# One transformer block, fp32 in split parts: the order of loads and first work of the front end

### What is the reference?

```python
mod = jax.nn.silu(c) @ ada_w.T + ada_b
shift_msa, scale_msa, gate_msa, shift_mlp, scale_mlp, gate_mlp = jnp.split(mod, 6, axis=1)
h = _modulate(_layernorm(x), shift_msa, scale_msa)       # h * (1 + scale) + shift
x = x + gate_msa[:, None, :] * _attention(h, padding_mask, qkv_w, qkv_b, proj_w, proj_b)
h = _modulate(_layernorm(x), shift_mlp, scale_mlp)
h = jax.nn.gelu(h @ fc1_w.T + fc1_b, approximate=True) @ fc2_w.T + fc2_b
x = x + gate_mlp[:, None, :] * h
```

### What does the change do?

- The first modulation chunk is loaded ahead of x, the mask next, x in two halves with a semaphore each, the second modulation chunk ahead of the QKV weights. ScalarE writes the mask rows before it waits for the variances, and loads the square root's table after them.
- The gate rows (modulation chunks 2 and 5) are no longer computed ahead of the first scores but as fillers of query tiles 0 to 3 and 28 to 31 of step 0; the projections' fillers move four tiles later. Chunk 5 gets another place, and chunks 3 and 4 are loaded in step 1.
- The next step's Q/K weights are waited for by the first Q filler and not by the first score. Step 1's weights are loaded between K's stack copies, and VectorE splits them at query tile 2.
- The gates are stored and reloaded at the end of step 0's loads; the bias sums on GpSimd (`start_sums`) in step 0 wait for the last statistics.

```diff
@@ -88,7 +88,10 @@
             if n:
                 pieces.insert(len(pieces) - 2, ("proj", index, 0))
         slots = list(enumerate(pieces))
-        if n:
+        if n == 0:
+            slots = [(KT + t, piece) for t, piece in slots]
+            slots += [(row * (TILES - KT) + k, ("row", row, k)) for row in range(2) for k in range(KT)]
+        else:
             slots += [(TILES + 2 * (tt - len(groups)), ("proj", tt, 0)) for tt in range(len(groups), TT)]
     at, due = {}, {}
     for t, (what, i, part) in sorted(slots):
@@ -101,6 +104,8 @@
 
     if n is None:
         return i % 2
+    if what == "row":
+        return 1 - i
     if n == G - 1:
         return 0 if what == "ada" else 1
     return (i + 1) % 2 if what == "proj" and i < 6 else i % 2
@@ -268,6 +273,7 @@
         mod_step = sem("mod_step")
         gates_stored = sem("gates_stored")
 
+        x_first = sem("x_first")
         x_loaded = sem("x_loaded")
         mask_loaded = sem("mask_loaded")
         mask_rows = sem("mask_rows")
@@ -363,7 +369,7 @@
 
         def ada(i):
 
-            return ada_late[:, i - 3] if i in (3, 4) else ada_w[:, {0: 0, 1: 1, 2: 2, 5: 3}[i]]
+            return ada_late[:, {3: 0, 4: 1, 5: 0}[i]] if i > 2 else ada_w[:, i]
 
         def stacks(n):
 
@@ -440,11 +446,12 @@
             sp.dma_start(ada_bias[:, :], ada_bt).then_inc(small_loaded, 16)
             sp.dma_start(gate_bias[:, :], ada_bg.broadcast_to((B, 2 * C))).then_inc(small_loaded, 16)
             sp.dma_start(row2[0:B, :], proj_b[0].broadcast_to((B, C))).then_inc(small_loaded, 16)
-            sp.dma_start(x_next[:, :, :], row_block(x, 0)).then_inc(x_loaded, 16)
             sp.dma_start(ada(0), ada_wt[0]).then_inc(ada_loaded[0], 16)
+            sp.dma_start(mask_u8[:, :], mask[0:1].broadcast_to((P, S))).then_inc(mask_loaded, 16)
+            sp.dma_start(x_next[:, 0:TT // 2, :], row_block(x, 0)[:, 0:TT // 2, :]).then_inc(x_first, 16)
+            sp.dma_start(x_next[:, TT // 2:TT, :], row_block(x, 0)[:, TT // 2:TT, :]).then_inc(x_loaded, 16)
+            sp.dma_start(ada(1), ada_wt[1]).then_inc(ada_loaded[1], 16)
             sp.dma_start(qkv_in[:, :], at(wqkv, 0)).then_inc(wqkv_loaded, 16)
-            sp.dma_start(ada(1), ada_wt[1]).then_inc(ada_loaded[1], 16)
-            sp.dma_start(mask_u8[:, :], mask[0:1].broadcast_to((P, S))).then_inc(mask_loaded, 16)
             for i in (2, 5):
                 sp.dma_start(ada(i), ada_wt[i]).then_inc(ada_loaded[i], 16)
 
@@ -463,10 +470,12 @@
                 for h in range(HG):
                     stack_rows(q_lo, stacks(n)[0], 2, h, q_loaded)
 
-            def stack_k(n):
+            def stack_k(n, weights=None):
 
                 sp.wait_ge(k_hi_ready, n + 1)
                 for h in range(HG):
+                    if weights is not None and h == 2:
+                        load_wqkv(weights)
                     stack_rows(k_hi, stacks(n)[1], 0, h, k_loaded)
                     stack_rows(k_hi, stacks(n)[1], 2, h, k_loaded)
                     if h == 0:
@@ -515,25 +524,20 @@
             def lone_step(n, ln1):
                 if n == 0:
                     stack_q(0)
-                    stack_k(0)
-                    load_wqkv(1)
+                    stack_k(0, 1)
                     sp.dma_start(attn_acc[:, :, :], row_block(x, 0)).then_inc(acc_loaded, 16)
                     sp.wait_ge(even_low[0], TT // 2)
                     sp.wait_ge(odd_low[0], TT // 2)
                     sp.dma_start(x_next[:, :, :], row_block(x, 1)).then_inc(x_loaded, 16)
-                    for i in (3, 4):
-                        sp.dma_start(ada(i), ada_wt[i]).then_inc(ada_loaded[i], 16)
                     sp.dma_start(w_proj[:, :], at(wproj, 0)).then_inc(wproj_loaded, 16)
-                    sp.wait_ge(ada_done, 4)
+                    sp.wait_ge(ada_done, 3)
                     sp.wait_ge(mask_rows, 2)
                     sp.dma_start(alt_k[STACK:STACK + 3, :, :].bitcast(F32), k_st[STACK:STACK + 3, :, :].bitcast(F32)).then_inc(alt_primed, 16)
                     sp.dma_start(alt_q[MASK_ROW:MASK_ROW + 1, :, :].bitcast(F32), q_st[MASK_ROW:MASK_ROW + 1, :, :].bitcast(F32)).then_inc(alt_primed, 16)
-                    sp.wait_ge(gates_ready, 3)
-                    sp.dma_start(gate_dram, gate_rows[:, :]).then_inc(gates_stored, 16)
-                    sp.dma_start(bias_dram, gate_bias[:, 0:C]).then_inc(gates_stored, 16)
-                    sp.wait_ge(gates_stored, 32)
-                    load_gate(0)
-                    load_bias(0)
+                if n == 1:
+                    sp.wait_ge(ada_done, 4)
+                    for i in (3, 4):
+                        sp.dma_start(ada(i), ada_wt[i]).then_inc(ada_loaded[i], 16)
                 if n < G - 1:
                     stack_q(n + 1)
                     stack_k(n + 1)
@@ -543,6 +547,13 @@
                 late_rows_and_denominators(n)
                 if n < G - 1:
                     load_wqkv(n + 2)
+                if n == 0:
+                    sp.wait_ge(gates_ready, 3)
+                    sp.dma_start(gate_dram, gate_rows[:, :]).then_inc(gates_stored, 16)
+                    sp.dma_start(bias_dram, gate_bias[:, 0:C]).then_inc(gates_stored, 16)
+                    sp.wait_ge(gates_stored, 32)
+                    load_gate(0)
+                    load_bias(0)
                 if n > 0:
                     load_wproj(n, n)
                     load_gate(0)
@@ -698,6 +709,8 @@
 
             def start_sums(b):
 
+                if known(b, 0):
+                    pool.wait_ge(stat_ready, 3)
                 pool.wait_ge(acc_loaded, 16 * (b + 1))
                 pool.wait_ge(bias_loaded, 16 * (b + 1))
                 for t in range(TT):
@@ -733,6 +746,10 @@
                     qk_weights_low(1)
                     v_weights_low(1)
                 if m is None and n < G - 1:
+                    if n == 0:
+                        for h in range(HG):
+                            pool.wait_ge(q_loaded[h], 16 * 3)
+                            pool.wait_ge(k_loaded[h], 16 * 3)
                     pool.wait_ge(q_full_ready, HALVES * (n + 2))
                     nc.gpsimd.tensor_copy(q_hi[:, :], qf[:, :]).then_inc(q_hi_ready, 1)
                     q_low(n + 1)
@@ -897,9 +914,10 @@
                 nc.scalar.activation(k_st[MASK_ROW:MASK_ROW + 1, :, :], row, ACT.Copy, scale=NEG, bias=-NEG).then_inc(mask_rows, 1)
                 nc.scalar.activation(q_st[MASK_ROW:MASK_ROW + 1, :, :], row, ACT.Copy).then_inc(mask_rows, 1)
 
+            set_mask_rows(0)
             act.wait_ge(consts_ready, 2)
+            nc.scalar.activation(table_warm[:, :], eps_col[:, 0:1], ACT.Sqrt)
             standard_deviation(0, 0)
-            set_mask_rows(0)
             even_high(0, 0, range(0, TT, 2))
 
             def lone_start(n, ln1):
@@ -950,8 +968,6 @@
 
                     for what, half in due.get(t, ()):
                         if what == "v" and more:
-                            if known(n, 0) and half == 0:
-                                act.wait_ge(gates_stored, 32)
                             v_out(n + 1, half, tail_half(None if m is not None else n, what, half))
 
                 for t in range(TILES):
@@ -1020,7 +1036,7 @@
                 dve.wait_ge(mod_step, 2 * which + 2)
 
             def gate_row(row):
-                nc.vector.tensor_tensor(gate_rows[:, row * C:(row + 1) * C], tail_place(row)[0:B, :],
+                nc.vector.tensor_tensor(gate_rows[:, row * C:(row + 1) * C], tail_place(1 - row)[0:B, :],
                                         gate_bias[:, row * C:(row + 1) * C], ALU.add).then_inc(gates_ready, 1)
 
             def gated_bias_row():
@@ -1038,8 +1054,13 @@
 
             def variance1(b):
 
-                dve.wait_ge(x_loaded, 16 * b + 16)
+                if known(b, 0):
+                    dve.wait_ge(x_first, 16)
+                else:
+                    dve.wait_ge(x_loaded, 16 * b + 16)
                 for t in range(TT):
+                    if known(b, 0) and t == TT // 2:
+                        dve.wait_ge(x_loaded, 16)
                     last = nc.vector.bn_stats(bn6[:, t, :], x_next[:, t, :])
                 last.then_inc(norm_step, 1)
                 dve.wait_ge(norm_step, 3 * b + 1)
@@ -1197,13 +1218,6 @@
                     mask_q_or_k(n, 1)
                     dve.wait_ge(v_t, 1)
                     nc.vector.tensor_copy(v_tok[:, :, :].rearrange("p t c -> p (t c)"), pair[V_PAIR][:, :]).then_inc(v_ready, 1)
-                    dve.wait_ge(ada_done, 3)
-                    gate_row(0)
-                    gated_bias_row()
-                    dve.wait_ge(ada_done, 4)
-                    gate_row(1)
-                    qk_weights_high(1)
-                    v_weights_high(1)
                 elif m is None and ln1 is not None:
                     pick_mod(0, ln1)
                     dve.wait_ge(mod_ready[0], ln1 + 1)
@@ -1271,6 +1285,11 @@
```

(22 more changed lines are left out.)

### Where does the old version spend its time?

The page is one execution under the profiler, slowest core; times in us unless marked ns, Lnnn a source line. Parts: engine busy times, 40 slices in busy tenths (PEclk is TensorE's granted clock), DMA queues, the critical chain, the costliest instruction groups (busy, mean ns, idle before and its releaser), DMA issues.

```text
span 2167.0 us, 25764 instructions
## 1 busy us (share of the span) xinstructions
PE 2037.8 (94%) x9184; PEld 1325.6 (61%) x9184; DVE 1179.3 (54%) x1684; ACT 1502.7 (69%) x2209; POOL 481.2 (22%) x377
## 2 busy tenths in 40 slices
PE   6888998999999999999999999999999999998999
PEld 6535445466575757657475665746667474665887
DVE  5748557367372646747455383826728263564224
ACT  3578787868577685868758486877858677587332
POOL 2301110033211203063030212243221210333120
PEclk9979999899999999999999999999999999999999
DMA  4802120251401304144130303218030220403111
GB/s 160 238 17 64 40 68 1 70 156 59 114 20 35 88 21 119 51 107 156 60 102 22 101 21 68 81 55 229 21 87 17 57 65 21 131 21 102 59 39 58
DMA packets 65115, 162.52 MB, mean 75 GB/s; under 512 B 9413, under 2 KB 11989, under 8 KB 62199
## 3 DMA queue, kind: packets, MB, share of 16 engines
q1 hardware_dynamic: 65018, 161.26, 26.0%
HBM read 94.99 MB, written 14.70 MB: 51 GB/s over the span
## 4 chain that ended last, share of the span: by engine, by line
PE 71%; DVE 14%; ACT 8%; issue 4%; SPq 2%; DMA 1%; POOL 0%; DVEq 0%; ACTq 0%
PE pair L1683 13%; PE tail L1597 12%; PE tail L1444 9%; DVE neg_max L1287 8%; PE tail L1401 7%; PE pair L1401 7%; PE pair L1669 6%; PE pair L1424 6%; PE pair L1444 4%; ACT pair L963 4%; PE pair L1469 3%; ACT probs L980 2%; SPq L453 1%; DVE attn_acc L1172 1%; PE pair L1385 1%
## 5 line engine op out<-in xcount | busy, mean ns | idle before, releaser
L963 ACT ACTIVATE pair<-pair,neg_max 128x1024 f32<-128x1024 f32 x512 | 557.5, 1089 | 121.6 <-DVE neg_max L1287 119.7
L1287 DVE TENSOR_REDUCE neg_max<-pair 128x1 f32<-128x1024 f32 x512 | 604.9, 1219 | 48.3 <-PE pair L1669 46.5
L980 ACT ACTIVATE probs<-pair 128x1024 f32<-128x1024 f32 x512 | 494.8, 1022 | 87.2 <-PE pair L1683 53.4
L1669 PE MATMUL pair<-k_st,q_st 97*128 97x512 f32 x896 | 298.6, 418 | 39.2 <-ACT pair L963 31.4
L1683 PE MATMUL pair<-q_st,k_st 99*128 99x512 f32 x896 | 281.9, 427 | 17.2 <-ACT probs L980 11.0
L1683 PEld LDWEIGHTS pair<-q_st,k_st 99*128 99x128 f32 x896 | 151.3, 190 | 206.9 <-ACT probs L980 138.3
L1597 PE MATMUL tail<-probs,v_tok 128*32 128x512 f32 x2048 | 272.1, 609 | 2.3 <-ACT probs L980 2.3
L661 POOL TENSOR_TENSOR w_lo<-w_in,w_hi 128x512 fp32r<-128x512 f32 x128 | 162.4, 1288 | 476.7 <-ACT w_hi L870 289.7
L1669 PEld LDWEIGHTS pair<-k_st,q_st 97*128 97x128 f32 x896 | 161.6, 193 | 117.6 <-ACT pair L963 76.7
L676 POOL TENSOR_TENSOR qkv_lo<-qkv_in,qkv_hi 128x512 fp32r<-128x512 f32 x48 | 61.6, 1302 | 762.6 <-DVE qkv_hi L1126 621.9
L1329 DVE TENSOR_TENSOR attn_ch<-tail,den_bc 128x512 f32<-128x512 f32 x32 | 22.1, 692 | 335.2 <-PE tail L1597 334.5
(11 more groups left out here) (152 smaller groups left out, 3264.9 us busy)
## 6 DMA issues: line engine op xcount, KB each, us to landing
w_in<-in_wfc SPq DMA_DIRECT2D x16, 1026.0 KB, 5.0
w_in<-in_wfc SPq DMA_DIRECT2D x64, 256.0 KB, 3.0
q_st<-q_hi SPq DMA_DIRECT2D x112, 128.0 KB, 2.4
k_st<-k_hi SPq DMA_DIRECT2D x112, 128.0 KB, 2.4
qkv_in<-in_wqkv SPq DMA_DIRECT2D x16, 769.5 KB, 4.4
x_next<-in_x SPq DMA_DIRECT2D x4, 2048.0 KB, 11.1
attn_acc<-in_x SPq DMA_DIRECT2D x4, 2048.0 KB, 8.6
mlp_acc<-in_fc_b SPq DMA_DIRECT2D x4, 2048.0 KB, 16.4
```

What stands on the lines that cost most here:

```text
L963: nc.scalar.activation(dst[:, :], dst[:, :], ACT.Exp, bias=neg_max[:, t:t + 1], accum_out=den[:, t:t + 1]).then_inc(exp_done, 1)
L980: nc.scalar.activation(probs[:, (kt % 2) * HG + h, :], place(units, "key", j)[:, :], ACT.Exp).then_inc(exp_done, 1)
L1287: nc.vector.tensor_reduce(neg_max[:, t:t + 1], place(units, "score", t)[:, :], AX_X, ALU.max, negate=True).then_inc(neg_max_ready, 1)
L1669: last = nc.tensor.matmul(dst[:, half * N:(half + 1) * N], stacks(n)[0][0:MAX_ROW, h, qt * P:(qt + 1) * P], stacks(n)[1][0:MAX_ROW, h, hal ...
```

### What were the times without the change?

| | before |
|---|---|
| median of 3 executions | 2165.06 us (2160.81 to 2167.0) |
| profiled execution: span | 2167.0 us |
| PE (TensorE matmul) busy | 94% |
| PEld (weight load) busy | 61% |
| DVE (VectorE) busy | 54% |
| ACT (ScalarE) busy | 69% |
| POOL (GpSimd) busy | 22% |
| mean granted TensorE clock | 0.979 |
| chain that ended last | PE 71%, DVE 14%, ACT 8%, issue 4%, SPq 2% |

### What happened to the run time?

Faster: a run takes 0.67% less time than it did.

| | before | changed |
|---|---|---|
| median of 6 executions | 2164.39 us (2160.81 to 2167.99) | 2149.78 us (2146.35 to 2152.97) |
| profiled execution: span | 2167.0 us | 2146.7 us |
| mean granted clock in it | 0.979 | 0.987 |

The ratio of the times is 0.9933, 95% interval 0.9922 to 0.9945: 14.6 us less (2164.39 - 2149.78).

What follows compares the result with a forecast made beforehand. The prediction took the first 160 us, lying end to end on the path that sets the end, as what the change acts on. Gains of 4 + 12 - 1 + 5 + 5 = 25 us led from 2165 to 2140 us, range 2132 to 2152.

Steps and rivals of the forecast that it cites:

- a microsecond saved at the front stays: First 160 us, end to end on the path that sets the end: a microsecond saved there should leave the time whole.
- Start: First modulation chunk ahead of x: columns end near 23 us, VectorE's work near 24 us becomes the limit; 4 us gained.
- Scores ahead of the weights: First scores need only the stacks; load 4 us earlier, tiles 0 to 4 beside it, tile 5 about 12 us earlier.
- The charge of 1 us for the gate rows: Gate-row pieces, about as long as a tile's projection piece, with three more VectorE additions: 1 us lost.
- Bias sums: GpSimd's sums, moved behind the last statistics, no longer hold VectorE's 5.22 us copy or meet the path: 5 us gained.
- Clock: Last tiles and first keys run at the full clock, not 0.50, once the sums are moved: 5 us more.
- The way to end slower: Late gate store, reload, sums and gating; TensorE stalls at tile 4 and step 0's attention output: 2175 us, chance slower 0.02.

### Why was the prediction right in direction and range, and 10 us too low?

The forecast was 2140 us, range 2132 to 2152. The measured 2149.78 us lies in the range. The main cause of the gain is that step 0's scores no longer wait for the gate rows and for the next step's weights. A kernel with the new order at the start and the moved bias sums, but the old waits ahead of the scores, had its attention output of step 0 at 150.66 us; the changed kernel had it at 140.17, 10.5 us earlier, 8.2 of them at the scores themselves and 2.3 by a clock that stayed up behind them. The other two parts together brought 9.3 us (159.95 - 150.66). In the times the earlier scores are worth about half: the kernel with the other two parts took 7.1 us off the kernel before (ratio 0.9963, 0.9952 to 0.9974), the changed kernel 14.6 (0.9933, 0.9922 to 0.9945), so 7.5 us are left for the earlier scores.

The forecast added 4 us for the start, 12 less 1 for the scores, 5 for the bias sums and 5 for the clock: 25. Taken one after the other in the traces they are 3.9, 9.1 less 0.9, 5.4 and 2.3 us: 19.8.

- **That a microsecond saved at the front stays, right in the traces.** From step 0's attention output to the end the traced executions of before and after take 2007.0 and 2006.5 us.
- **Start, forecast 4 us, right.** With the first modulation chunk ahead of x the transposes start at 24.04 us instead of 27.96. The new start alone took 4.1 us off the time and brought the attention output 3.9 us forward. The limit was not the one forecast, though, so the exact size is partly luck. The forecast had the modulation's columns done near 23 us and VectorE's weight work, near 24, as the limit. VectorE was done at 23.62 us, and the transposes stood behind the columns, which ended at 24.04, since their chunk landed at 17.01 us and not at about 16.
- **Scores ahead of the weights, forecast 12 us less 1 for the gate rows; the 12 was 9.1.** With the start and the sums the same, the copy after query tile 23 comes at 90.47 us instead of 99.53. The step that was too generous is the overlap: the forecast had five tiles run beside the weights' load. TensorE ran five, but VectorE took only two maxima and then sat 2.63 us waiting for the weights, since it splits them ahead of the third tile's maximum. The load was also priced at its old 4.43 us and took 6.14 us between K's stack copies, and TensorE, without a matmul for 3.03 us before the first Q filler, then ran at the 1.2 GHz level up to about 66 us. With both gate rows' pieces in that wait the clock stayed at 1.00, and the copy came at 90.44 us, no earlier; how the missing 3 us divide between VectorE's order and the load is not shown. The load's new place is worth having all the same: behind the stack copies the attention output came 5.1 us later, and the time was 2152.99 us. The charge of 1 us for the gate rows fits: from the copy after tile 23 to the last maximum the changed kernel takes 12.08 us (102.55 - 90.47) where the old fillers take 11.17 (110.70 - 99.53).
- **Bias sums, forecast 5 us, right.** VectorE's small copy after tile 23 had stood still beside GpSimd's sums and stopped the scores. With the sums moved the copy took 0.18 us instead of 5.22, and on top of the new start the moved sums brought the attention output 5.4 us forward (156.09 - 150.66).
- **Clock, forecast 5 us; it was 2.3, and the reason was wrong.** The forecast laid the low clock of the last tiles and first keys to that stall, so moving the sums was to cure it. With the sums moved alone the granted clock was at 0.50 from 112 to 122 us all the same, and from the last maximum to the attention output it took 39.7 us (153.63 - 113.96), no less than the 39.3 us of before (159.95 - 120.63). In the changed kernel the clock stayed at 1.00, and it took 37.6 us (140.17 - 102.55), against 40.0 with the same sums and start and the old fillers (150.66 - 110.70).
- **What held the clock were the gate-row pieces.** The kernels with the old fillers have the scores alone at tiles 24 to 31, and the clock fell to 0.50 there. In the changed kernel the pieces of the next step's V reach tile 27 and the gate rows tile 31, and it stays at 1.00. With both gate rows moved to tiles 0 to 3 it fell again, at 100 to 102 us. The low clock then cost 1.7 us in the key tiles, and the four tiles without pieces gave 1.05 back. The times, 2148.10 and 2149.66 us, are not told apart, so as a gain this effect is nil. Nor is it certain: with the pieces in place but the weights loaded behind the stack copies, the clock fell at 112 to 114 us, behind the last tile. The Trainium skill ("TensorE: Matmul & The Clock Gate", section "What's actually happening") states that the array is throttled by default and that activity releases it; these two traces agree, 2.41 of 4 us busy ahead of the fall against 4.00 of 4 where the clock stayed.
- **The way to end slower came in part.** It was that TensorE stalls for the weights and again for the late sums, and loses its clock through the whole key stretch. TensorE did stall ahead of the first Q filler, for 3.03 us, but its clock was back at 1.00 by 68 us. A second stall at the attention output did not come: the gate store, the reload and the sums came late, at 109 to 129.67 us, and GpSimd's splitting of step 2's weights ended at 134.64 us, before the attention output at 140.17.
- **The rest of the 10 us is the base.** The traces gave 19.8 us (159.95 - 140.17) where 25 were forecast: 5.2 us. The rest lies between traces and medians. The forecast's durations came from an execution of 2168.86 us and were taken from a median of 2165.06; the medians differ by 14.6 us only. The shorter executions of the kernel before have the higher mean granted clock (0.984 in the one of 2156.62 us, 0.980 in the one of 2168.71), but where they save their time is open, for none of them is traced.

### What carries over to other kernels?

A wait belongs at the first instruction that needs it: here it was at the first score, though only a filler four tiles later reads those weights, and moving it (with the gate rows behind it) brought 10.5 us in the traces, the two other parts together 9.3. A wait that moves on one engine must move on the others too: VectorE's split of the weights still stood ahead of the third tile. A load that was issued earlier, into a queue full of copies, took 6.14 us instead of 4.43, so give it its new duration. Take the base of a sum from the execution that gave the rows, and look at the spread of the executions before you promise the sum: here the traced executions differ by 20.3 us and the medians by 14.6.

### What did the runs show of the hardware?

A short VectorE copy from SBUF to SBUF can wait for a whole run of GpSimd instructions. The 128x24 copy, 0.18 us by itself, started at 104.02 us beside GpSimd's sums (8 x 1.24 us) and ended at 109.24 us, just when the last GpSimd instruction in the row, the gating of the projection weights, ended (107.94 + 1.26 = 109.20 us). In the kernel with the start alone it again took 5.20 us, to 105.24, and the last GpSimd instruction ended at 105.20. In the kernels with the sums moved it took 0.18 us. The row of before:

```profile
107.94 1.26 POOL L711 TENSOR_TENSOR w_proj<-w_proj,gate 128x512 f32<-128x512 f32 x1
```

VectorE's maxima from PSUM kept their 1.22 us beside the same sums, and in the changed kernel the statistics of the next batch's x (8 instructions) took 4.84 us beside them, where those of the first batch had taken 4.85 alone:

```profile
119.73 4.84 DVE L1064 BATCH_NORM_STATS2 bn<-x_next 128x6 f32<-128x512 f32 x8
```

The Trainium skill ("SBUF — State Buffer", section "SBUF: two separate sides") has VectorE and GpSimd share a pair of ports under an exclusive lock, which is held "for the whole instruction". The trace agrees that the copy is blocked, but not for one instruction alone: the 5.2 us are an estimated four to five of GpSimd's (5.2 / 1.24), and the measurement decides. That the port pair is what it waits for is the page's reading; no run here shows it.
